# The second layer of a three-layer block: steps unrolled, small operations moved from VectorE to ScalarE and TensorE, products one step ahead

## What was changed

The loop is unrolled. The second and third normalisations go from VectorE to ScalarE, each as two operations (add the negative mean, then scale), and so does the addition of 1e-6 to the sum of the keys, which then stands between two VectorE operations. Bias rows of the output go from GpSimd's sums on the residual to two products with a row of ones, split in high and rest, for each tile. The transposed input has two pairs of buffers; TensorE makes the products of step g+1 after the output product of step g-1. The normalised rows of the third layer are written where the store reads them, with no copy on GpSimd. The scan results, key times value and mixed output now use single buffers, and `LINKS` is 10 for 11. The parts of the diff that matter:

```diff
-            x2T_hi, x2T_lo = sbb("x2T_hi", [P, C, STEP], F32R), sbb("x2T_lo", [P, C, STEP], F32R)
+            x2T_hi, x2T_lo = ([sbb(f"x2T_{part}{n}", [P, C, STEP], F32R) for n in range(2)] for part in ("hi", "lo"))
...
+
+            def turn2(g, t):
+                return swap[t] if g == 1 else (keys1[0], queries1[0])[t]
...
-            pool.wait_ge(bproj_in, 16)
...
-            def step(g):
-                key_times_value(g, 0)
-                for t in range(2):
-                    pool.wait_ge(xn2_done, g * 2 + t + 1)
-                    at = row(resid, g * 2 + t)
-                    nc.gpsimd.tensor_tensor(at, at, bproj_row[:, :], ALU.add).then_inc(bproj_added, 1)
...
+            for g in range(STEPS):
+                for u in range(2):
+                    key_times_value(g, u)
+                    if (g, u) == (0, 1):
...
+                    if g and u == 1:
+                        third_norm(g - 1)
...
+            def second_normed(g, t):
+                i = g * 2 + t
+                act.wait_ge(mean2_done, 2 if i == NT - 1 else 1)
+                act.wait_ge(rstd2_done, 2 if i == NT - 1 else 1)
+                if g:
+                    act.wait_ge(t2_mm, i - 1)
+                nc.scalar.activation(xn2[:, t, :], resid[:, i, :], ACT.Identity, bias=minus_mean2[:, i:i + 1]).then_inc(xn2_centred, 1)
+                act.wait_ge(xn2_centred, i + 1)
+                nc.scalar.activation(xn2[:, t, :], xn2[:, t, :], ACT.Copy, scale=rstd2[:, i:i + 1]).then_inc(xn2_done, 1)
+
+            def third_normed(g, t):
+                i = g * 2 + t
...
+                nc.scalar.activation(xn3[:, i, :], resid[:, i, :], ACT.Identity, bias=minus_mean3[:, t:t + 1]).then_inc(xn3_centred, 1)
+                act.wait_ge(xn3_centred, i + 1)
+                nc.scalar.activation(xn3[:, i, :], xn3[:, i, :], ACT.Copy, scale=rstd3[:, t:t + 1]).then_inc(xn3_done, 1)
+
+            def key_sum_eps(g, u):
                 n = g * 2 + u
...
+                act.wait_ge(eps_made, 1)
+                act.wait_ge(links, n * LINKS + 1)
+                nc.scalar.activation(key_sum[:, :], key_sum[:, :], ACT.Identity, bias=key_eps[:, 0:1]).then_inc(eps_added, 1)
...
+            for t in range(2):
+                second_normed(0, t)
...
                 turned2(0, t)
+            second_normed(1, 0)
             l2_weight(1, wq1_hi)
+            second_normed(1, 1)
+            gate(0, 0, 0)
+            for t in range(2):
+                turned2(1, t)
...
+            key_sum_eps(0, 0)
+            for t in range(2):
+                second_normed(2, t)
+            gate(0, 0, 2)
+            for g in range(STEPS):
+                if g:
+                    key_sum_eps(g, 0)
+                    if g >= 2:
+                        router_logits(g - 2)
+                for k in range(3):
+                    gate(g, 1, k)
+                if g == 0:
+                    l2_weight(3, wp_hi)
+                if g == 1:
+                    for t in range(2):
+                        second_normed(3, t)
+                mixed_high(g, 0)
+                if g < STEPS - 1:
+                    gate(g + 1, 0, 0)
+                    gate(g + 1, 0, 1)
+                if g and g == STEPS - 1:
+                    pass
+                key_sum_eps(g, 1)
+                if g < STEPS - 1:
+                    gate(g + 1, 0, 2)
+                if g < STEPS - 2:
+                    for t in range(2):
+                        turned2(g + 2, t)
+                if g:
+                    for t in range(2):
+                        third_normed(g - 1, t)
+                    normed_turned(g - 1)
+                if g == STEPS - 1:
+                    router_logits(g - 1)
+                mixed_high(g, 1)
             act.wait_ge(l2_mm, 6 * STEPS)
             piece_high(0, 0, None)
+            for t in range(2):
+                third_normed(STEPS - 1, t)
             normed_turned(STEPS - 1)
             router_logits(STEPS - 1)
...
-            def second_normed(g):
...
-                    nc.vector.tensor_scalar(xn2[:, t, :], row(resid, g * 2 + t),
-                                            meanvar2[:, i, 0:1].rearrange("p a b -> p (a b)"), rstd2[:, i],
-                                            ALU.subtract, ALU.mult).then_inc(xn2_done, 1)
...
+            def key_scan(g, u):
...
                 dve.wait_ge(l2_act, n * 3 + 1)
                 nc.vector.tensor_tensor_scan(key_sum[:, :], carry[:, :], key_exp[u][:, :], 0.0, ALU.mult, ALU.add).then_inc(links, 1)
-                dve.wait_ge(links, at + 1)
-                nc.vector.tensor_scalar(key_sum[:, :], key_sum[:, :], 1e-6, None, ALU.add).then_inc(links, 1)
-                dve.wait_ge(links, at + 2)
-                nc.vector.reciprocal(key_inv[:, :], key_sum[:, :]).then_inc(links, 1)
 
             def chain_middle(g, u):
...
-                dve.wait_ge(links, at + 4)
+                nc.vector.tensor_tensor_scan(value_sum[:, :], carry[:, :], key_value[:, :], 0.0, ALU.mult, ALU.add).then_inc(links, 1)
+                dve.wait_ge(eps_added, n + 1)
+                nc.vector.reciprocal(key_inv[:, :], key_sum[:, :]).then_inc(links, 1)
...
-            def third_normed(g):
...
-                    nc.vector.tensor_scalar(xn3_now[:, t, :], row(resid, g * 2 + t), meanvar3[:, t, 0:1], rstd3[:, t:t + 1],
-                                            ALU.subtract, ALU.mult).then_inc(xn3_done, 1)
...
+            for t in range(2):
+                turned2(1, t)
...
+            for g in range(STEPS):
+                key_scan(g, 0)
+                if g:
+                    mixed_rest(g - 1, 1)
                 else:
-                    mixed_rest(g - 1, 1)
-                chain_front(g, 0)
+                    dve.wait_ge(bproj_split, 2)
+                    nc.vector.tensor_tensor(bproj_lo[:, :], bproj_raw, bproj_hi[:, :].bitcast(F32), ALU.subtract).then_inc(bproj_split, 1)
                 chain_middle(g, 0)
                 chain_back(g, 0)
-                if not at_start(g):
+                if g:
                     second_output(g - 1)
                     dve.wait_ge(l2_done, g * 2)
-                if not (at_start(g) or at_end(g)):
-                    second_normed(g + 1)
-                if not at_start(g):
                     third_stats(g - 1)
                     dve.wait_ge(bn3, g * 2)
-                if not at_start(g):
-                    mixed_rest(g, 0)
                     third_means(g - 1)
-                    if at_end(g):
-                        chain_front(g, 1)
-                    third_normed(g - 1)
-                    if not at_end(g):
-                        chain_front(g, 1)
-                if not at_end(g):
+                key_scan(g, 1)
+                mixed_rest(g, 0)
+                chain_middle(g, 1)
+                if g < STEPS - 2:
                     for t in range(2):
-                        turned2(g + 1, t)
-                if at_start(g):
-                    chain_front(g, 1)
-                chain_middle(g, 1)
-                if at_start(g):
-                    mixed_rest(g, 0)
+                        turned2(g + 2, t)
                 chain_back(g, 1)
...
+            def unit_product(g, u, k):
+                n = g * 2 + u
+                ps, hi, lo = ((keys1[u], wk1_hi, wk1_lo), (queries1[u], wq1_hi, wq1_lo), (keys2[u], wk2_hi, wk2_lo))[k]
...
             def unit_products(g, u):
-                n = g * 2 + u
-                if u == 0:
-                    if not at_start(g):
-                        pe.wait_ge(l2_act, g * 6 - 3)
-                    pe.wait_ge(t2_hi, g * 4 + 2)
-                    keep_warm(keys2[0], 4)
-                    pe.wait_ge(t2_hi, g * 4 + 4)
-                    keep_warm(keys2[0], 3)
-                pe.wait_ge(t2_lo, g * 2 + 2)
...
-                    last.then_inc(l2_mm, 1)
+                for k in range(3):
+                    unit_product(g, u, k)
...
+            def bproj_rows(t):
+                pe.wait_ge(bproj_split, 3)
+                pe.matmul(swap[t][:, :], ones_r[:, :], bproj_hi[:, :], start=True, stop=False)
+                pe.matmul(swap[t][:, :], ones_r[:, :], bproj_lo[:, :], start=False, stop=False)
...
             def second_output(g):
...
-                for link in (7, 8, 9, 10, 11):
+                for link in (6, 7, 8, 9, 10):
                     pe.wait_ge(links, (g * 2 + 1) * LINKS + link)
-                    keep_warm(swap[0], 3 if link < 11 else 4)
+                    keep_warm(swap[0], 3 if link < 10 else 4)
                 pe.wait_ge(o_lo_done, g * 2 + 2)
+                if g:
+                    pe.wait_ge(lg_out, g * 2)
                 for t in range(2):
+                    bproj_rows(t)
...
                         last = split_matmul(swap[t][:, :], o_hi[:, c, P * t:P * t + P], o_lo[:, c, P * t:P * t + P],
-                                            wp_hi[:, c, :], wp_lo[:, c, :], c == 0, c == C - 1)
```

(106 more changed lines are left out.)

156 lines of the change are left out of this document (52 added, 104 removed).

## The program it belongs to

```python
def _L0_attn_ref(x, Wq1, bq1, Wk1, bk1, Wk2, bk2, Wproj, bproj):
    V = x
    K = jnp.exp(_linear(x, Wk1, bk1))
    K_cum = jnp.cumsum(K, axis=1) + 1e-06
    S = jnp.cumsum(K * V, axis=1) / K_cum
    Q = jax.nn.sigmoid(_linear(x, Wq1, bq1))
    O_ar = S * Q
    zero = jnp.zeros_like(x[:, :1, :])
    E = jnp.concatenate([zero, V[:, 1:, :] - O_ar[:, :-1, :]], axis=1)
    qk2_in = jnp.concatenate([zero, x[:, :-1, :]], axis=1)
    K2 = _ma_k_activation(_linear(qk2_in, Wk2, bk2))   # sigmoid(0.02 x / sqrt(512))
    S2 = jnp.cumsum(K2 * E, axis=1)
    Q2 = _ma_q_activation(Q)
    Q2 = jnp.concatenate([zero, Q2[:, :-1, :]], axis=1)
    O_ma = S2 * Q2
    return _linear(O_ar + O_ma, Wproj, bproj)
...
x = x + _L0_attn_ref(_layernorm(x, axis=-1), L0_attn_Wq1, ...)
x = x + _L0_ffn_ref(_layernorm(x, axis=-1), ...)
```

## Where the time went without the edit

| what | value |
|---|---|
| median of 3 runs | 1154.82 us (1152.99 to 1155.3) |
| profiled execution | 1154.4 us, its span 1152.6 us |
| busy in the span | TensorE 1094.9, VectorE 891.3, ScalarE 590.3, GpSimd 219.2 us |
| 650 to 670 us | TensorE 18.61, VectorE 18.69, ScalarE 2.82, GpSimd 6.75 us busy; granted clock 1.00 |
| 670 to 690 us | TensorE 15.02, VectorE 18.16, ScalarE 6.11, GpSimd 4.36 us busy; 0.95 |
| 690 to 710 us | TensorE 20.00, VectorE 18.36, ScalarE 3.56, GpSimd 4.71 us busy; 0.96 |
| 730 to 750 us | TensorE 20.00, VectorE 18.75, ScalarE 5.07, GpSimd 6.62 us busy; 1.00 |

### Its profile

How to read it: one execution, slowest core, us unless ns; L and a number is a source line. 1 busy time by engine, 2 the same in 40 slices (tenths; PEclk the granted TensorE clock), 3 DMA queues, 4 the chain that set the end, 5 groups by cost and what they waited for, 6 DMA issues and landing times.

```text
span 1152.6 us, 18958 instructions
## 1 busy us (share of the span) xinstructions
PE 1094.9 (95%) x5862; PEld 931.5 (81%) x5863; DVE 891.3 (77%) x1702; ACT 590.3 (51%) x1092; POOL 219.2 (19%) x201
## 2 busy tenths in 40 slices
PE   4999999999999999999988889988999999999994
PEld 3788888888888888888877879978788888888883
DVE  6599899898999989899887998968376666466461
ACT  3577666677666677666644322232154544344330
POOL 4321001111001111011103223222123233133131
PEclk9999999999999999999999999989999999999998
DMA  6210111110111100111003200074355657366211
GB/s 228 92 40 8 47 45 45 45 42 4 45 45 45 45 28 18 45 45 45 1 31 126 74 1 0 1 292 140 125 192 167 226 178 216 101 205 206 67 32 17
DMA packets 20229, 96.73 MB, mean 84 GB/s; under 512 B 4240, under 2 KB 4256, under 8 KB 13024
## 3 DMA queue, kind: packets, MB, share of 16 engines
q1 hardware_dynamic: 15136, 86.54, 20.8%
q0 software_dynamic: 5056, 9.72, 4.4%
HBM read 87.85 MB, written 9.18 MB: 84 GB/s over the span
## 4 chain that ended last, share of the span: by engine, by line
PE 78%; DVE 12%; ACT 3%; issue 3%; DMA 1%; POOL 0%; DVEq 0%; ACTq 0%; SPq 0%; POOLq 0%
PE proj L1302 11%; PE proj L1303 10%; PE proj L1304 10%; PE turn L1419 3%; PE gate L1302 3%; PE up L1304 3%; PE gate L1304 3%; PE gate L1303 3%; PE up L1303 3%; PE up L1302 3%; PE y_ps L1303 3%; PE y_ps L1304 3%; PE y_ps L1302 3%; PE mix L1363 3%; PE score L1409 2%
## 5 line engine op out<-in xcount | busy, mean ns | idle before, releaser
L829 DVE TENSOR_TENSOR w_lo<-w_raw,w_hi 128x2048 fp32r<-128x2048 f32 x48 | 108.4, 2289 | 46.1 <-ACT w_hi L763 26.4
L417 POOL TENSOR_TENSOR qbd_lo<-qT,qbd_hi 32x256 fp32r<-32x256 f32 x64 | 47.9, 749 | 479.7 <-PE score L1410 454.4
L670 ACT ACTIVATE keys<-proj 64x512 fp32r<-64x512 f32 x128 | 76.0, 594 | 103.5 <-PE proj L1304 101.7
L763 ACT ACTIVATE w_hi<-w_raw 128x2048 fp32r<-128x2048 f32 x48 | 90.0, 1910 | 51.2 <-PE y_ps L1304 32.3
L798 ACT ACTIVATE gate_tanh<-gate 128x512 f32<-128x512 f32 x38 | 22.7, 598 | 162.1 <-PE up L1304 162.1
L1302 PE MATMUL proj<-ctx_hi,wk_hi 128*128 128x512 f32 x256 | 101.7, 397 | 1.9 <-issue 0.8
L1302 PE MATMUL proj<-wv_hi,ctx_hi 128*128 128x512 f32 x256 | 103.3, 404 | 0.0
L1303 PE MATMUL proj<-wv_lo,ctx_hi 128*128 128x512 f32 x256 | 100.7, 393 | 0.0
L1304 PE MATMUL proj<-wv_hi,ctx_lo 128*128 128x512 f32 x256 | 100.5, 393 | 0.0
L1303 PE MATMUL proj<-ctx_lo,wk_hi 128*128 128x512 f32 x256 | 100.0, 391 | 0.0
L1304 PE MATMUL proj<-ctx_hi,wk_lo 128*128 128x512 f32 x256 | 100.0, 390 | 0.0
(11 more groups left out here) (263 smaller groups left out, 2850.1 us busy)
## 6 DMA issues: line engine op xcount, KB each, us to landing
w_raw<-in_gate_up SPq DMA_DIRECT2D x16, 2048.0 KB, 8.5
ctx_raw<-in_ctxT SPq DMA_DIRECT2D x16, 1024.0 KB, 4.8
w_raw<-in_down SPq DMA_DIRECT2D x16, 1024.0 KB, 6.0
mask_raw<-in_mask SPq DMA_DIRECT2D x32, 128.0 KB, 2.5
resid<-in_x SPq DMA_DIRECT2D x2, 1024.0 KB, 7.6
l_raw<-in_wk SPq DMA_DIRECT2D x2, 1024.0 KB, 5.8
normed_rows<-xn SPq DMA_DIRECT2D x8, 256.0 KB, 9.1
out<-resid SPq DMA_DIRECT2D x8, 256.0 KB, 9.1
```

The costliest lines, as they stand in the source:

```text
L670: nc.scalar.activation(keys[own, j, half, :], proj[u % 2][own, :], ACT.Copy).then_inc(kv_hi, 1)
L763: nc.scalar.activation(hi, raw, ACT.Copy).then_inc(piece_hi[n], 1)
L829: return nc.vector.tensor_tensor(out_lo, whole, hi.bitcast(F32), ALU.subtract)
```

## On the chip

Slower: a run takes 0.68% more time than it did.

| what | before | after |
|---|---|---|
| median | 1154.6 us (1152.99 to 1155.3, 4 runs) | 1161.59 us (1161.33 to 1162.81, 4 runs) |
| profiled execution, its span | 1154.4, 1152.6 us | 1161.33, 1159.6 us |
| busy: TensorE, VectorE | 1094.9, 891.3 us | 1104.6, 875.4 us |
| busy: ScalarE, GpSimd | 590.3, 219.2 us | 617.1, 202.7 us |

The kernel became slower: the ratio is 1.0068, its 95% interval 1.0053 to 1.0084. VectorE lost 15.9 us of work and TensorE gained 9.7 us.

What follows compares the result with a forecast made beforehand. VectorE and TensorE bind by turns; TensorE's remaining 30.8 us cycle exceeds VectorE's lightened step. Of 14.4 us at best, 10 us were counted; with 1.5 us more at the end, net gain about 8.5: 1146.5 us, range 1138 to 1153.

Steps and rivals of the forecast that it cites:

- four products to a step, about 1 us: Second layer, TensorE: the bias rows add four products to each step, about 1 us, counted against the turn-round gain.
- turn-round of 4.8 us: Second layer, TensorE waiting for the turned input: second buffers and products a step ahead remove 4.8 us, 14.4 at three boundaries.
- the 8.5 us that were counted: Whole kernel: forecast net gain of about 8.5 us, after the costs on TensorE and of the last normalisation.
- 18.3 us off VectorE: Second layer: VectorE loses the 1e-6 addition and both normalisations, 18.3 us, a ceiling if VectorE alone were the limit.
- The adverse case named beforehand: ScalarE's order delays the reciprocal 3 us in eight units: 24 us lost against 18 gained, about 1161 us; slower 0.11.
- The first step gained nothing: Second layer's first step: no gain, because its start hangs on the weights' arrival and splitting.
- the two dependent operations of the last normalisation: Behind the last output: ScalarE's two operations for each last normalisation take some 1.5 us more, which nothing hides.

## Afterwards

### Why the prediction was wrong

**The main cause.** The forecast was 1146.5 us, the kernel took 1161.59 us, against 1154.6 before. What made it slower are the bias rows of the output, written as products with a single row on TensorE, whose queue sets the pace after the change. With that part alone put back on GpSimd the kernel took 1152.96 us, 8.6 us less and 0.15% under the kernel before. With the same bias from as many products, but over 128 rows, it took 1153.23 us. With the bias products left out it took 1149.82 us. The rest of the change is worth a small gain; the single-row products turned it into a loss of 7 us.

**The step that was mis-sized: "four products to a step, about 1 us".** In the changed kernel 3.60 us pass from one tile's bias to the next tile's, in a stretch at the full clock. With products over 128 rows it is 3.22 us, and with no bias 2.77 (701.20 to 703.97 us). A tile's bias thus costs 0.83 us, 1.66 a step, of which the single row is 0.38 a tile: the pair takes 0.66 us for 0.46, and the first real product behind it 0.43 for 0.24. In the six tiles of the first three output products that makes 2.3 us.

From the first scan of keys to the last sum into the residual 139.28 us pass in the changed kernel and 130.93 with 128 rows, 8.35 us less. Beside these 2.3 us, 2.55 lie in the first half of the last output product, which took 8.08 us with single rows and 5.53 with 128. Twice 1.63 us lie where both kernels make the same products: a train of 32 `keep_warm` transposes took 5.44 us for 3.81, and from the first `keep_warm` behind TensorE's last wait to the last output product 7.89 us passed (750.68 to 758.57) for 6.26 (747.20 to 753.46). There the granted clock is what differs: 0.50 from 699 to 702 us and from 750 to 758 us in the changed kernel, against 1.00 from 698 to 701 us and from 751 to 754 us with 128 rows. In the last output product, at the clock of 0.50, the first product of a pair took 0.79 and 0.72 us and the real product behind a pair 0.73 and 0.72, where others took 0.43; that is about 1.2 us for its two tiles. So by an estimate from these rows some 3.5 us of the 8.4 are the single rows' own spacing, and the larger part is time at the lower clock.

Ahead of the last output product TensorE had been waiting, and in the changed kernel its clock stayed at 0.50 (1.2 GHz) from 750 to 765 us, while it was busy for 14 of these 15 us. By the Trainium skill, TensorE: Matmul & The Clock Gate, Part 1: The HAM clock gate, the default state is the throttled one, and activity releases it. The trace agrees as to the wait: the 10 `keep_warm` transposes right behind it took 2.50 us at the clock of 0.50. But the clock then stayed at 0.50 through these transposes, those of the normalised rows, the logits and the first half of the output product.

Whether the single rows bring the lower clock isn't shown. For it speaks the first half of the last output product in five kernels with single rows: 8.08 us in the changed kernel, 7.87 with the wait filled by 14 more transposes (1158.9 us), 7.18 with fewer `keep_warm` calls in the steps ahead (1152.0 us), 6.85 with both (1148.56 us) and 6.56 with ScalarE's order changed (1161.01 us), against 5.53 with the bias over 128 rows and 5.54 with other products of 128 rows in its place. With the wait filled and fewer calls ahead, the clock was 1.00 up to 750 us and 0.56 in the next 5, in which TensorE was busy throughout. Against it speaks that kernels without a single row had low stretches as well. Over 128 rows the clock was 0.50 from 755 to 757 us; with the bias left out it was 0.50 from 750 to 755 us, with TensorE busy for 4.73 of these 5; in the kernel before it was 0.64 and 0.68 from 755 to 765 us; and with the bias on GpSimd, where it was 1.00 from 755 to 765 us, two trains of `keep_warm` took 5.44 us. How the 8.4 us divide is read from one profiled execution of each kernel, and what made the clock lower in the changed kernel stays open.

**The step that was empty on paper: "turn-round of 4.8 us", 14.4 us at three boundaries.** It was taken for time in which TensorE could do nothing but wait for the turned input. TensorE's timeline of the kernel before shows what it did there (start us, us, what, count, and the idle time at the end):

```profile
719.10 0.60 PE L1443 MATMUL keys<-ident,xn 128*128 128x128 f32 x4
719.53 0.60 PE L1443 MATMUL queries<-ident,xn 128*128 128x128 f32 x4
719.97 1.85 PE L1504 MATMUL swap<-router_sb,x3T 128*128 128x8 f32 x16
721.68 1.81 PE L1309 MATMUL keys<-ident 128*128 128x128 f32 x14
723.71 0.39 PE L1302 MATMUL keys<-x2T_hi,wk_hi 128*128 128x256 f32 x1 [0.23 <-DVE x2T_lo L829]
```

The input's transposes and the logits are work that has to be done somewhere, and the 14 `keep_warm` transposes filled the rest; TensorE was idle for 0.23 us. What the second pair of buffers could hide is the time from 721.68 to 723.71 us, 2.0 of the 4.8. The transposes and logits now stand elsewhere in the same cycle, the logits openly so with 1.95 us. TensorE's cycle is 36.0 us for 35.6, each with a stretch at the lower clock, and 34.34 in the one that has none. So with the bias put back on GpSimd the rest of the change gained 0.15%, not the 8.5 us that were counted.

**The step that counted 18.3 us off VectorE against an unchanged TensorE.** The prediction saw rightly that VectorE would then wait for the output product, and it did: 14.8 us for 4.7. It took the `keep_warm` calls as a fixed part of TensorE's cycle, though in a cycle that TensorE limits they take time from it. Without them in the first steps the changed kernel took 1152.0 us, 9.6 less, and from the second output product to the third 29.65 us passed on TensorE for 34.34, so a cycle lost 4.7 us; in the kernel before the same edit gave 1155.33 us for 1154.44, no gain. So the change did move the limit from VectorE's chain to TensorE's queue, and what VectorE was relieved of, dummy transposes and bias products used up.

**The adverse case named beforehand** had the right time, 1161 us, for the wrong reason: ScalarE holding up the reciprocal by 3 us in each unit. The wait of the reciprocal for the 1e-6 came to 2.2 us in all, in one unit. ScalarE did hold up the high part of the mixed output; with its order changed so that this wait fell from 10.8 to 1.9 us, the kernel took 1161.01 us, as without. That the number agrees is chance.

**What held.** The first step gained nothing: the first scan of keys starts at 633.03 us for 631.80. And the two dependent operations of the last normalisation cost what was counted, 1.5 us: from the reciprocal deviation to the first logits 4.36 us pass (775.14 to 779.50), and 2.81 before (770.51 to 773.32).

### What to carry to other kernels

Before giving a job to TensorE "because it is only two products", look at which engine will be the limit once the change is in, and price the job by the shape it has: with a row of ones for 128 rows, its pair took 0.66 us for 0.46 and delayed the product behind it, and with the same sum over 128 rows of 1/128 the kernel took 8.4 us less. An interval that the chain of waits gives to other engines isn't idle time of the engine you want to free; read that engine's own timeline in it first. And calls that keep an engine's clock up are free only while another engine limits: after each change of the limit, look at them anew.

### What the runs showed of the hardware that had not been expected

A product over one row was dearer than one over 128, in its own spacing (0.66 us for a pair, and 0.46) and in that of the next (0.43 and 0.24 us). And the clock can stay low under a busy TensorE: it was 0.50 from 750 to 765 us in the changed kernel, with TensorE busy for 4.32, 4.73 and 5.00 of each 5 us, and 0.50 from 750 to 755 us with no bias product in the kernel, busy for 4.73. What keeps it there the runs don't show.

A second thing is a contention in the first step. In the changed kernel one operation on VectorE that takes 0.66 to 0.69 us elsewhere took 4.70 us, beside a large operation of GpSimd. VectorE's timeline, then GpSimd's, after the change:

```profile
648.16 4.70 DVE L1096 SCALAR_TENSOR_TENSOR o_lo<-mixed_out,o_hi 128x512 fp32r<-128x512 f32 x1 [1.19 <-ACT o_hi L738]
```

```profile
647.69 4.62 POOL L497 TENSOR_TENSOR wp_lo<-l_raw,wp_hi 128x2048 fp32r<-128x2048 f32 x1 [5.82 <-ACT wp_hi L683]
```

By the Trainium skill, GPSIMD Engine Reference, 1. Specifications, GpSimd shares its SBUF interfaces with VectorE, and they contend where VectorE's instruction has two inputs in SBUF. The trace agrees: this operation has two, and it lost 4.0 us. It took 4.70 or 4.71 us in all nine kernels with the change that were profiled, and at most 0.69 in the kernel before; what it costs the kernel was not measured.
